# Gate weights spread over the partitions by transfers in place of selector products

**Trace summary.** How to read it: one execution, slowest core, us unless ns; L and a number is a source line. 1 busy time by engine, 2 the same in 40 slices (tenths; PEclk the granted TensorE clock), 3 DMA queues, 4 the chain that set the end, 5 groups by cost and what they waited for, 6 DMA issues and landing times.

```text
span 166.8 us, 2278 instructions; the slowest of 8 cores (159.1 to 166.8 us)
## 1 busy us (share of the span) xinstructions
PE 153.2 (92%) x798; PEld 94.7 (57%) x798; DVE 94.7 (57%) x232; ACT 76.8 (46%) x136; POOL 37.2 (22%) x84
## 2 busy tenths in 40 slices
PE   6598999989997899999899779999999999999992
PEld 1223347457754783757666447788567566656440
DVE  4036668648788444669757361845662972335651
ACT  3127565324366202647626734888467535533000
POOL 7172005726437010342312632000200000000000
PEclk9999999599998555999999999999999999999998
DMA  5999995000000000000000000000000000001001
GB/s 128 252 247 245 235 308 237 0 4 4 0 0 2 0 6 0 0 2 4 0 2 4 2 0 0 2 4 0 0 0 0 0 0 4 0 0 62 0 0 62
DMA packets 2483, 7.56 MB, mean 45 GB/s; under 512 B 437, under 2 KB 1473, under 8 KB 2217
## 3 DMA queue, kind: packets, MB, share of 16 engines
q1 hardware_dynamic: 2185, 6.86, 14.9%
q10 hardware_dynamic: 288, 0.57, 1.2%
HBM read 6.88 MB, written 0.52 MB: 44 GB/s over the span
## 4 chain that ended last, share of the span: by engine, by line
PE 74%; DMA 10%; DVE 7%; ACT 3%; issue 2%; SPq 1%; POOL 1%; DVEq 0%; POOLq 0%
PE ps L1240 16%; DMA frames<-in_frames_dram 10%; PE ps L1007 8%; PE ps L982 7%; PE ps L984 6%; PE ps L983 6%; PE ps L1059 4%; PE ps L1018 3%; PE ps L1223 2%; DVE neg_max L758 2%; PE ps L1143 2%; PE ps L1092 2%; DVE stack L747 1%; PE ps L1095 1%; ACT p L486 1%
## 5 line engine op out<-in xcount | busy, mean ns | idle before, releaser
L942 DVE TENSOR_TENSOR act_f<-act_f,ps 128x1008 f32<-128x1008 f32 x16 | 19.2, 1203 | 18.6 <-PE ps L1223 16.3
L1240 PE MATMUL ps<-act_f,w 128*128 128x504 f32 x64 | 29.5, 585 | 0.0
L589 ACT ACTIVATE act_f<-ps,ffn_pack 128x504 f32<-128x504 f32 x32 | 20.5, 683 | 15.1 <-PE ps L984 15.0
L1007 PE MATMUL ps<-idle 128*128 128x512 bf16 x70 | 22.3, 465 | 1.3 <-DVE idle L632 1.3
L1018 PE MATMUL ps<-frames,conv_in 120*128 120x504 f32 x32 | 18.3, 705 | 2.8 <-DMA frames<-in_frames_dram 2.0
L758 DVE TENSOR_REDUCE neg_max<-ps 126x2 f32<-126x504 f32 (+1 forms) x24 | 15.2, 675 | 7.2 <-PE ps L1095 5.9
L1240 PEld LDWEIGHTS ps<-act_f,w 128*128 128x128 f32 x64 | 11.9, 189 | 9.9 <-issue 8.9
L982 PE MATMUL ps<-xh,w_hi 128*128 128x504 f32 x32 | 16.3, 508 | 0.0
L486 ACT ACTIVATE p<-ps 126x504 f32<-126x504 f32 x24 | 13.0, 586 | 6.6 <-PE ps L1116 5.7
L1018 PEld LDWEIGHTS ps<-frames,conv_in 120*128 120x128 f32 x32 | 6.3, 221 | 14.2 <-DMA frames<-in_frames_dram 8.4
L1007 PEld LDWEIGHTS ps<-idle 128*128 128x128 bf16 x70 | 7.5, 116 | 10.6 <-issue 5.8
(11 more groups left out here) (219 smaller groups left out, 248.8 us busy)
## 6 DMA issues: line engine op xcount, KB each, us to landing
frames<-in_frames_dram SPq DMA_DIRECT2D x4, 708.8 KB, 15.0
w_raw<-in_we_dram SPq DMA_DIRECT2D x1, 1024.0 KB, 19.3
w<-in_we_dram SPq DMA_DIRECT2D x1, 1024.0 KB, 21.1
pack<-in_pack_dram ACTq DMA_DIRECT2D x1, 493.0 KB, 7.0
frames<-in_frames_dram SPq DMA_DIRECT2D x2, 236.2 KB, 5.0
frames<-in_frames_dram SPq DMA_DIRECT2D x1, 472.5 KB, 8.3
out_dram<-total SPq DMA_DIRECT2D x1, 252.0 KB, 2.0
out_dram<-total SPq DMA_DIRECT2D x2, 126.0 KB, 1.8
```

The costliest lines, as they stand in the source:

```text
L589: act.activation(act_f[p][:, half, :], bank(UP + 2 * (n % 2) + half, D, CH), ACT.Gelu, bias=be1[:, 2 * e + half:2 * e + half + 1]).then_in ...
L942: V.tensor_tensor(act_f[p][:, :, :], act_f[p][:, :, :], share, ALU.mult).then_inc(s_weighed, 1)
L1007: mm(bank(k, 128, 512), idle[:, 0:128], idle[:, :], start=True, stop=True)
L1240: last = mm(bank(DOWN[c], D, CH), w2[:, cols], act_f[n % ACTS][:, half, :], start=False, stop=e == EXPERTS - 1 and half == 1)
```

**Old kernel.**

| | before |
|---|---|
| time, median of 2 | 168.86 us (168.56 to 169.16) |
| time of the profiled execution | 168.53 us |
| its span, slowest core (core 6) | 166.8 us |
| spans of all cores | 159.1 to 166.8 us |
| TensorE products busy | 153.2 us, 92% |
| VectorE busy | 94.7 us, 57% |
| ScalarE busy | 76.8 us, 46% |
| GpSimd busy | 37.2 us, 22% |
| selector products | 16, 7.9 us busy |
| DMA moved | 7.56 MB |

**Task.**

```python
gate_logits = jax.nn.relu(xf @ gw1 + gb1) @ gw2 + gb2
gate_weights = jax.nn.softmax(gate_logits, axis=-1)
top_w, top_idx = jax.lax.top_k(gate_weights, TOP_K)
top_w = jax.nn.softmax(top_w, axis=-1)
combine = combine.at[jnp.arange(T)[:, None], top_idx].add(top_w)
for e in range(E):
    h = jax.nn.gelu(xf @ we1[e] + be1[e], approximate=False)
    y = h @ we2[e] + be2[e]
    out = out + combine[:, e:e + 1] * y
```

**Change tried.** A row of the weights, one per expert and chunk, is copied to 128 partitions by a transfer from SBUF to SBUF, on the SP queue, 16 transfers in all; VectorE reads the copy in SBUF. The selector matrix with its load, cast and blanking is gone. The weights stay in plain fp32, so that the split into a high and a low part is gone (two router steps), the turning is a transpose, and the bias product is one fp32 product in place of two fp32r ones. In the order of work residual(z) and weigh(2) move up on VectorE, and up(6) ahead of down(0) on TensorE. The core of the diff:

```diff
-R_EXP, R_DIFF, R_END = 2, 13, 24
+R_EXP, R_DIFF, R_END = 2, 13, 22
...
-        pick = sb("pick", [D, EXPERTS, D], F32R)
         be2_two = sb("be2_two", [D, D])
-        be2_hi = sb("be2_hi", [D, D], F32R)
-        be2_lo = sb("be2_lo", [D, D], F32R)
+        be2_rows = sb("be2_rows", [D, D])
...
-        cat = sb("cat", [TILE, CT, D], F32R)
-        comb_t = [sb(f"comb_t{c}", [D, CH], F32R) for c in range(N_CH)]
+        comb = sb("comb", [TILE, CT, EXPERTS])
+        comb_t = [sb(f"comb_t{c}", [D, CH]) for c in range(N_CH)]
...
+        share0 = sb("share0", [D, EXPERTS * CH])
+        share = [x[:, 0:EXPERTS * CH].rearrange("p (e t) -> p e t", e=EXPERTS) for x in (share0, share1)]
...
-            sp.dma_start(pick_raw[:, :, :], A["pick"]).then_inc(s_pick, 16)
...
+            def share_out(c):
+                sp.wait_ge(s_ct_out, c + 1)
+                for e in range(EXPERTS):
+                    row = comb_t[c][e:e + 1, :].rearrange("p (a t) -> p a t", a=1).to_broadcast([1, D, CH])
+                    sp.dma_start(share[c][:, e, :], row).then_inc(s_share[c * EXPERTS + e], 16)
+            for c in range(N_CH):
+                share_out(c)
...
             def combine_out(c):
                 act.wait_ge(s_ct, c + 1)
-                act.activation(comb_t[c][:, :], bank(G[c], D, CH), ACT.Identity).then_inc(s_ct_out, 1)
+                act.wait_ge(s_blank, c + 1)
+                act.activation(comb_t[c][0:EXPERTS, :], bank(G[c], EXPERTS, CH), ACT.Identity).then_inc(s_ct_out, 1)
...
-                    act.activation(pick[0:2 * EXPERTS, :, :], pick_raw[:, :, :], ACT.Identity).then_inc(s_picked, 1)
...
-            blank = cell[:, 0:1].rearrange("p (a b) -> p a b", a=1)
-            V.tensor_copy(pick[:, :, :], blank.to_broadcast([D, EXPERTS, D])).then_inc(s_blank, 1)
-            V.tensor_copy(cat[:, :, 2 * EXPERTS:], blank[0:TILE].to_broadcast([TILE, CT, D - 2 * EXPERTS]))\
-                .then_inc(s_blank, 1)
-            dve.wait_ge(s_cell, 1)
+            for c in range(N_CH):
+                V.memset(comb_t[c][:, :], 0.0).then_inc(s_blank, 1)
...
                     elif k == 21:
-                        op = V.tensor_tensor(t[2], t[0], t[1], ALU.add)
-                    elif k == 22:
                         wait(dve, s_ct, c)
-                        op = V.tensor_copy(cat[:, :, 0:EXPERTS], t[2])
-                    elif k == 23:
-                        op = V.tensor_tensor(cat[:, :, EXPERTS:2 * EXPERTS], t[2], cat[:, :, 0:EXPERTS].bitcast(F32), ALU.subtract)
+                        op = V.tensor_tensor(comb[:, :, :], t[0], t[1], ALU.add)
...
-                    V.tensor_copy(be2_hi[:, :], bank(M0, D, D, 304)).then_inc(s_be2, 1)
+                    V.tensor_copy(be2_rows[:, :], bank(M0, D, D, 304)).then_inc(s_be2, 1)
...
-                dve.wait_ge(s_bc, n + 1)
-                share = bank(spread_bank(n), D, CH).rearrange("p (a b) -> p a b", a=1).to_broadcast([D, 2, CH])
-                V.tensor_tensor(act_f[p][:, :, :], act_f[p][:, :, :], share, ALU.mult).then_inc(s_weighed, 1)
+                c, e = divmod(n, EXPERTS)
+                dve.wait_ge(s_share[n], 16)
+                both = share[c][:, e, :].rearrange("p (a b) -> p a b", a=1).to_broadcast([D, 2, CH])
+                V.tensor_tensor(act_f[p][:, :, :], act_f[p][:, :, :], both, ALU.mult).then_inc(s_weighed, 1)
...
             router(0, range(R_EXP, R_END))
             normalise(z)
+            residual(z)
             weigh(0)
-            residual(z)
             weigh(1)
             gate_var(1)
+            weigh(2)
             gate_rstd(1)
             gate_norm(1)
-            weigh(2)
             gate_low(1)
             weigh(3)
...
-                    last = mm(bank(G[c], D, TILE, j * TILE), cat[:, j, :], eye_r[:, :], start=True, stop=True)
+                    last = nc.tensor.transpose(bank(G[c], EXPERTS, TILE, j * TILE), comb[:, j, :], eye[0:TILE, 0:TILE])
...
-            def spread(n):
-                c, e = divmod(n, EXPERTS)
-                pe.wait_ge(s_ct_out, c + 1)
-                if n == 0:
-                    pe.wait_ge(s_picked, 1)
-                wait(pe, s_weighed, n - 1 if n > EXPERTS else n)
-                mm(bank(spread_bank(n), D, CH), pick[:, e, :], comb_t[c][:, :], start=True, stop=True).then_inc(s_bc, 1)
             def bias(c):
-                pe.wait_ge(s_be2, 3)
+                pe.wait_ge(s_be2, 2)
                 pe.wait_ge(s_ct_out, c + 1)
                 pe.wait_ge(*((s_o_out, B), (s_resid, B))[c])
-                mm(bank(DOWN[c], D, CH), be2_hi[:, :], comb_t[c][:, :], start=True, stop=False)
-                mm(bank(DOWN[c], D, CH), be2_lo[:, :], comb_t[c][:, :], start=False, stop=False)
+                mm(bank(DOWN[c], D, CH), be2_rows[:, :], comb_t[c][:, :], start=True, stop=False)
...
             up(4)
-            spread(0)
             output(z)
             bias(0)
             up(5)
-            spread(1)
             gate_centre(1)
+            up(6)
             down(0)
-            up(6)
-            spread(2)
             down(1)
             gate_t(1)
             up(7)
-            spread(3)
             gate(1)
             down(2)
             logits(1)
...
                     up(n + 5)
                 if n == 6:
                     combine_t(1)
-                if n + 1 < UNITS:
-                    spread(n + 1)
```

More of the change, by code:

```diff
@@ L140, in build @@
         rope = [sb(f"rope{i}", [TILE, 2, 2, 2, ROT]) for i in range(2)]
-        stack_mem = [sb(f"stack{i}", [128, 8 * T + WIDE - T], F32R) for i in range(3)]
+        with ExitStack() as pair_mem:
+            stack_mem = [sb(f"stack{i}", [128, 8 * T + WIDE - T], F32R, where=pair_mem) for i in range(2)]
+        share1 = sb("share1", [D, 2 * (8 * T + WIDE - T) + 4])
+        stack_mem.append(sb("stack2", [128, 8 * T + WIDE - T], F32R))
         stack = [x[:, 0:8 * T].rearrange("p (s j t) -> p s j t", s=2, j=4) for x in stack_mem]
@@ L150, in build @@
             w1_raw = sb("w1_raw", [D, EXPERTS * HID], where=raw_mem)
-            pick_raw = sb("pick_raw", [2 * EXPERTS, EXPERTS, D], where=raw_mem)
             ones = sb("ones", [128, TILE], where=raw_mem)
@@ L194, in bank @@
             return ps[0:rows, k, at:at + cols]
-        def spread_bank(n):
-            return BC + (n % 2 if n > EXPERTS else 0)
         TR = 0
@@ L203, in build @@
         G = (0, 1)
-        BC, UP = 0, 2
+        UP = 2
         def score_bank(b, k):
@@ L215, in build @@
         OUT = ((M0, 0), (M0, 0), (M1, 256), (M1, 256))
-        (s_conv_in, s_pack, s_token, s_masks, s_ffn_in, s_pick, s_raw1, s_raw2, s_pool_c, s_idle, s_rowsum, s_wide, s_prepared, s_prep, s_fold, s_fold_hi,
+        (s_conv_in, s_pack, s_token, s_masks, s_ffn_in, s_raw1, s_raw2, s_pool_c, s_idle, s_rowsum, s_wide, s_prepared, s_prep, s_fold, s_fold_hi,
          s_fold_lo, s_conv, s_relu, s_bn, s_normed, s_normed1, s_hs_hi, s_hs_lo, s_hs_lo1, s_stat, s_square, s_proj,
@@ L221, in build @@
          s_resid, s_cen, s_sq2, s_chain2, s_var2, s_pow, s_root, s_varis, s_xn, s_xt, s_xh, s_xl, s_gate, s_gh, s_logit, s_router, s_rexp,
-         s_ct, s_ct_out, s_bc, s_up, s_gelu, s_down, s_weighed, s_total, s_out0, s_out1, s_wsplit,
-         s_gsplit, s_picked, s_be2, s_cell, s_blank) = (sem(n) for n in (
-            "s_conv_in s_pack s_token s_masks s_ffn_in s_pick s_raw1 s_raw2 s_pool_c s_idle s_rowsum s_wide s_prepared s_prep s_fold s_fold_hi "
+         s_ct, s_ct_out, s_up, s_gelu, s_down, s_weighed, s_total, s_out0, s_out1, s_wsplit,
+         s_gsplit, s_be2, s_cell, s_blank) = (sem(n) for n in (
+            "s_conv_in s_pack s_token s_masks s_ffn_in s_raw1 s_raw2 s_pool_c s_idle s_rowsum s_wide s_prepared s_prep s_fold s_fold_hi "
             "s_fold_lo s_conv s_relu s_bn s_normed s_normed1 s_hs_hi s_hs_lo s_hs_lo1 s_stat s_square s_proj "
@@ L228, in build @@
             "s_resid s_cen s_sq2 s_chain2 s_var2 s_pow s_root s_varis s_xn s_xt s_xh s_xl s_gate s_gh s_logit s_router s_rexp "
-            "s_ct s_ct_out s_bc s_up s_gelu s_down s_weighed s_total s_out0 s_out1 s_wsplit "
-            "s_gsplit s_picked s_be2 s_cell s_blank").split())
+            "s_ct s_ct_out s_up s_gelu s_down s_weighed s_total s_out0 s_out1 s_wsplit "
+            "s_gsplit s_be2 s_cell s_blank").split())
         s_frames = [sem(f"s_frames{k}") for k in range(len(FRAME_PARTS))]
+        s_share = [sem(f"s_share{n}") for n in range(UNITS)]
         s_m_dma, s_out = (s_m_dma0, s_m_dma1), (s_out0, s_out1)
@@ L390, in _ @@
             pool.tensor_tensor(gw1_lo[:, :], gw1, gw1_hi[:, :].bitcast(F32), ALU.subtract).then_inc(s_gsplit, 1)
-            pool.memset(be2_two[:, 2 * EXPERTS:], 0.0)
-            pool.tensor_copy(be2_two[:, 0:2 * EXPERTS].rearrange("p (a e) -> p a e", a=2),
-                             be2.rearrange("p (a e) -> p a e", a=1).to_broadcast([D, 2, EXPERTS])).then_inc(s_be2, 1)
+            pool.memset(be2_two[:, EXPERTS:], 0.0)
```

(9 more changed lines are left out.)

**After the run.** New time over old: 1.552, so slower.

The time rose from 169.1 us (median of 10 runs) to 263.65 us (median of 13). The ratio, taken as all ratios here over the runs in which neither half of the chip ran longer at a lower clock, is 1.552, 95% interval 1.544 to 1.560. The profiled execution took 261.1 us with a span of 259.3 us on core 1; all cores lie between 251.9 and 259.3 us. Since no core escapes, this isn't a matter of one core.

The account below looks back on a forecast made before the run. TensorE bounds the kernel from 105 us on; with the change, TensorE and VectorE wait for every share. 112.1 + 2 + 16 x 9.5 + 4.9 = 271 us of span, 273 us of time; predicted 272 us, range 165 to 284 us.

Parts of the forecast that it names:

- What bounds the kernel, and what the change wins there: TensorE from 105 us on: 16 selector products save 3.7 us, bias products give back 0.8 us, 2.9 us won if transfers are in time.
- What it costs: one row as the source of 252 KB: The 16 transfers: one source partition feeds sixteen engines no faster than one, so TensorE and VectorE wait for every share.
- The size of the rate: The row transfers: 258 kB take 9.5 us each, between 15 and 6.5 us; the skill's 27.2 GB/s port also gives 9.5 us.
- the two bounds: One engine's rate: 17 GB/s from the loads, 40 GB/s from the stores, so 15 and 6.5 us for a transfer.
- The sum: Whole span: 112.1 us to weight eviction, 2 us start, 16 x 9.5 us transfers, 4.9 us tail, giving 271 us.
- The tail from the last multiplication to the end: End of the span: 4.9 us, from 6.6 us before, of which 1.7 us were another unit's products.
- The strongest way to the other side: The transfers: one-partition reads run like reads spread over 128, landing in 2.0 us, time 166.0 us; no separate chance given.

**Why the prediction was right.**

The forecast was 272 us (its sum gives 271 us of span and 273 us of time), 3% above the measured 263.65 us. The way in which the change costs time was right; two terms of the sum were off and partly cancelled. By its points:

- **What bounds the kernel, and what the change wins there.** It said that TensorE bounds the kernel from 105 us on, that 16 selector products at 0.23 us are worth 3.7 us, that the two fp32 bias products give back 0.8 us, and that 2.9 us would be won if the copies came in time. The runs bear this out as a whole: with the 16 transfers reading from 128 partitions in place of one row (so that the weights multiplied are wrong), and all else as changed, the kernel took 166.85 us against 169.88 us, 3.0 us less, and the bias product took 0.84 us on the chain of waits. That 3.0 us comes so near to 2.9 us is partly luck, as the interval of the ratio, 0.967 to 0.988, allows 2 to 5.5 us, and the 3.7 us of the selector products was not measured by itself.
- **What it costs: one row as the source of 252 KB.** It took one source row to feed sixteen DMA engines no faster than it feeds one, so that VectorE and TensorE wait for every copy. That the source row is the limit was right, and it is the main cause of the measured 1.55: the copies came mostly 9.6 us apart, VectorE waited 110.9 us for them and TensorE 61.4 us for VectorE, while transfers with the same bytes and packets, read from 128 partitions, landed in 2.6 us and brought the time down by 97 us. With half the bytes from one row (the copy of half a row used twice, so that the result is wrong) the distance was 5.0 us and the time 194.95 us, so that it is a rate, 26 to 28 GB/s. What one engine alone draws from a row was not measured; the part on one engine is not shown.
- **The size of the rate.** No row of the kernel before had it; the two bounds, 17 and 40 GB/s for one engine, gave 15 and 6.5 us for a transfer, and with them the sum would have been 359 or 223 us of span. The 9.5 us was called an estimate near their middle, which is 10.8 us. The rows don't single it out, and as far as they go it is luck that it came within 0.1 us of the measured 9.6 us. Nor do they give the upper end of the range, 284 us, which lies far below what the slower bound gives. The Trainium skill, "SBUF — State Buffer", section "Door 1: The DMA port swizzle", gives 27.2 GB/s for a port of SBUF and puts partitions 0 to 3 on one port and 4 to 7 on another. At that rate 258 kB take 9.5 us, an estimate from the page's figure. The trace agrees with both: 26 to 28 GB/s while rows of one four are read, 48, 48 and 51 GB/s in the three stretches in which the queue passed from one four to the other.
- **The sum.** It took 2 us for the start and 16 x 9.5 = 152 us for the transfers, one strictly after the other; this term was too large. From the first issue at 112.0 us to the last multiplication at 252.4 us passed 140.4 us, 8.8 us a transfer, because at each passage from one four of rows to the other transfers overlap, and the last copy of each four came only 8.9, 6.6, 3.2 and 3.7 us after the one before. With the source rows four apart (the wrong rows for seven experts) that overlap is there nearly all the time, and the kernel took 211.15 us. The tail from the last multiplication to the end was put at 4.9 us and took 6.9 us (252.4 to 259.3 us). Most of this was a misreading: from the 6.6 us that it took before, the forecast took off the 1.7 us of another unit's products, but the 1.20 us of the last multiplication ran at the same time as these (from 160.23 us, the products from 160.13 us), so that without them the tail is shorter by about 0.3 us only, 6.3 us by this estimate. The other 0.55 us is the clock, to which the forecast gave nothing: the last four passes took 2.24 us in place of 1.69 us. Together -13.7 and +2.0 us: the forecast span of 271 us comes to 259.3 us, as measured.
- **The strongest way to the other side** was that reads of one row run as fast as reads spread over 128, which would have given 166.0 us. The kernel in which they are spread took 166.85 us: the alternative was priced well, and it was false, as reads of one row made it 263.65 us.

**What to carry to other kernels.**

A transfer has a price at its source as well as at its destination. To copy one row to 128 partitions reads that row 128 times: 252 KB took 9.6 us here, and a selector product that does the same took 0.23 us of TensorE. Look at GB/s beside the DMA busy share: 0.87 busy at 26 GB/s was a queue that waited for one source, and the first store of the output, on the same queue, landed after 17.8 us in place of 2.0 us. Before work is moved to another engine to save 3 us, find the row of the profile that shows that engine doing this very kind of access; where there is none, that step carries the risk.

**What the runs showed of the hardware.**

- Transfers out of one source row got 26 to 28 GB/s for all sixteen engines together, and rows 0 to 3 share that rate, as do rows 4 to 7. Rows four apart gave 49 and 51 GB/s to transfers that follow each other.
- Transfers of one queue overlap in part: the multiplications of the last two units started 3.7 us apart (248.75 and 252.45 us), most others 9.6 us. This fits engines that don't keep step, so that only those that lagged had still to read; it was not read engine by engine.
- Issues on the SP queue took up to 9.7 us each while earlier transfers were under way (9.63 and 9.72 us in the chain), and 0.47 to 0.62 us when the source was spread. A queue that is behind holds its issuing engine.
- The clock went down with the waiting: TensorE, idle about half of the time, was granted 0.61 to 0.76 in most stretches from 112 us on, against 1.00 before, but 1.00 from 149 to 153 us, where it was busy throughout; with the source spread over 128 partitions the clock stayed up. A unit's four passes on the chain took up to 3.70 us against 1.69 us. Nearly all of this lay in the shadow of the copies, mostly 9.6 us apart; in the tail it cost about 0.55 us (2.24 us for the last four passes against 1.69 us).
